# Moving the variance, root and shift of two layer norms to GpSimd in a fused attention and expert kernel

**Profile.** How to read it: one execution, slowest core, us unless ns; L and a number is a source line. 1 busy time by engine, 2 the same in 40 slices (tenths; PEclk the granted TensorE clock), 3 DMA queues, 4 the chain that set the end, 5 groups by cost and what they waited for, 6 DMA issues and landing times.

```text
span 2387.8 us, 43844 instructions
## 1 busy us (share of the span) xinstructions
PE 2093.3 (88%) x14528; PEld 1219.2 (51%) x14529; DVE 1434.9 (60%) x2432; ACT 1212.1 (51%) x1798; POOL 976.6 (41%) x1224
## 2 busy tenths in 40 slices
PE   4999999899998348999999898899899799979976
PEld 2455554454454124466556555544646666454454
DVE  4788888888985723346446554543645756444364
ACT  3687777777666212345445454433534655343354
POOL 2127788878877540132233332311412342130142
PEclk9999999999998669999999999999999899999988
DMA  5477776675763743678768774945876887774573
GB/s 134 114 196 175 167 182 155 170 194 151 174 149 88 194 123 98 152 178 220 188 159 201 205 197 116 274 121 149 213 198 160 204 212 199 191 197 133 145 170 80
DMA packets 557528, 401.42 MB, mean 168 GB/s; under 512 B 211030, under 2 KB 478422, under 8 KB 557456
## 3 DMA queue, kind: packets, MB, share of 16 engines
q1 hardware_dynamic: 512400, 328.45, 51.4%
q0 software_dynamic: 45056, 72.09, 14.2%
HBM read 310.94 MB, written 101.06 MB: 173 GB/s over the span
## 4 chain that ended last, share of the span: by engine, by line
PE 47%; issue 6%; DVE 4%; ACT 4%; another core or an unknown queue 2%; DMA 0%; POOL 0%; ACTq 0%; DVEq 0%; POOLq 0%
PE psum L1455 26%; PE psum L1464 17%; PE psum L1440 3%; ACT wdn L854 2%; DVE a L1233 2%; DVE xgt L1223 1%; ACT wgu L846 1%; DVE wgu L1145 1%; DVE apair L1240 0%; ACT ys L923 0%; DMA xg<-pairs,gslots 0%; POOL out_dram L748 0%; DVE wdn L1150 0%; POOL spare L718 0%
## 5 line engine op out<-in xcount | busy, mean ns | idle before, releaser
L1455 PE MATMUL psum<-xgt,wgu 128*128 128x256 f16 (+3 forms) x6144 | 877.6, 306 | 52.0 <-DVE wgu L1145 25.2
L1455 PEld LDWEIGHTS psum<-xgt,wgu 128*128 128x128 f16 x6144 | 560.1, 101 | 367.8 <-issue 36.1
L718 POOL TENSOR_TENSOR spare<-spare 128x1 f32<-128x1 f32 x160 | 95.9, 599 | 1038.0 <-PE psum L1464 496.4
L1464 PE MATMUL psum<-wdn,apair 128*128 128x512 f16 x1944 | 456.9, 386 | 58.5 <-ACT ys L923 36.3
L1007 DVE TENSOR_REDUCE mx<-psum 128x2 f32<-128x512 f32 x512 | 327.8, 684 | 97.1 <-PE psum L1314 82.8
L1233 DVE SCALAR_TENSOR_TENSOR a<-psum,sg 128x512 f32<-128x512 f32 x128 | 88.1, 688 | 434.3 <-PE psum L1455 379.1
L1223 DVE COPY xgt<-psum 128x1024 f16<-128x1024 f16 x256 | 167.9, 687 | 297.3 <-PE psum L1440 271.0
L923 ACT ACTIVATE ys<-psum,slots 128x512 f32<-128x512 f32 x256 | 162.6, 688 | 311.7 <-PE psum L1464 302.3
L1464 PEld LDWEIGHTS psum<-wdn,apair 128*128 128x128 f16 x1944 | 185.9, 99 | 262.6 <-DVE apair L1240 36.8
L667 POOL DMA_INDIRECT lists<-entry,dest x256 | 272.7, 1065 | 115.1 <-issue 70.3
L829 ACT ACTIVATE prob<-psum 128x512 f32<-128x512 f32 x512 | 277.2, 597 | 71.7 <-PE psum L1327 38.7
(11 more groups left out here) (148 smaller groups left out, 1902.3 us busy)
## 6 DMA issues: line engine op xcount, KB each, us to landing
wraw<-in_L_ffn_w_gate_up_dram SPq DMA_DIRECT2D x256, 512.0 KB
wraw<-in_L_ffn_w_down_dram SPq DMA_DIRECT2D x128, 512.0 KB
x<-in_x_dram SPq DMA_DIRECT2D x16, 1024.0 KB
qs<-qh SPq DMA_DIRECT2D x256, 64.0 KB
xr<-in_x_dram SPq DMA_DIRECT2D x16, 1024.0 KB
out_dram<-x SPq DMA_DIRECT2D x16, 1024.0 KB
pairs<-xs SPq DMA_DIRECT2D x16, 1024.0 KB
qs<-ql SPq DMA_DIRECT2D x128, 64.0 KB
```

Source lines behind the costliest of these rows:

```text
L1455: mm = pe.matmul(ps_gu[:, s, h, 0:nt * P], w[:, a, k, :], xgt[:, c, k, 0:nt * P], start=(k == 0 and (a, c) == (0, 0)), stop=(k == KB - 1 a ...
L1464: mm = pe.matmul(psum[:, Y_BANK[i] + n2, :], apair[:, o, k, c * P:(c + 1) * P], w[:, a, k, :], start=(k == 0 and (a, o) == (0, 0)), stop=( ...
```

**Timings so far.**

- time, median of 3 runs: 2396.45 us (2393.04 to 2401.93)
- profiled execution, its own time: 2389.48 us
- its span: 2387.8 us
- mean granted TensorE clock: 0.959 of full speed
- TensorE busy: 2093.3 us (88%)
- VectorE busy: 1434.9 us (60%)
- ScalarE busy: 1212.1 us (51%)
- GpSimd busy: 976.6 us (41%)

**Task.**

```python
def _layernorm(x, axis=-1, eps=1e-05):
    m = jnp.mean(x, axis=axis, keepdims=True)
    v = jnp.var(x, axis=axis, keepdims=True)
    return (x - m) / jnp.sqrt(v + eps)

# x: (16, 256, 1024), ctx_512: (16, 256, 256)
x = x + jnp.tanh(g_xattn[0]) * attention(_layernorm(x), ctx_512, ctx_512)   # head size 32, softmax over 256 keys
x = x + jnp.tanh(g_ffn[0]) * experts(_layernorm(x), w_cls, bias, w_gate_up, w_down)
```

**Patch.** GpSimd now makes the scaled variance, the root, the negated mean and the shift of both norms in one chain of four operations; VectorE signals it after the aggregations. The aggregations of the query norm move from the end of slot 0 to the first half of slot 1, GpSimd's part of it from slot 0, ahead of a maxima pair, to slot 1. On ScalarE the two query norm copies run in the second half of slot 2 and the first half of slot 3 (before: both halves of slot 2), and the high key halves in the first half of slot 2 (before: slot 3). VectorE's low key halves move from slot 4 to slot 6, and the transposing DMA of the first key half goes behind the query rows and the rows of maxima in SyncE's queue.

```diff
@@ -248,7 +248,6 @@
         setup_act = sem("setup_act")
         wc_t = sem("wc_t")
         var_ready = sem("var_ready")
-        rstd_ready = sem("rstd_ready")
         nmr_ready = sem("nmr_ready")
         xq_ready = sem("xq_ready")
         q_in = [sem("q_in0"), sem("q_in1")]
@@ -470,10 +469,11 @@
                 if on(b, 3):
                     load_x(b + 3)
                 if on(b, 2):
-                    turn_k(b + 2, par, 0)
                     q_rows(b + 2, par, 0)
                 if on(b, 1):
                     maxima_rows(b + 1, 1 - par, 0)
+                if on(b, 2):
+                    turn_k(b + 2, par, 0)
                 if on(b, 3):
                     load_c(b + 3)
                 if on(b, -1):
@@ -586,8 +586,12 @@
 
             def power(which, n):
 
+                scale = XS_SCALE ** -2
                 pool.wait_ge(var_ready, n)
-                pool.tensor_tensor(rstd[:, which], veps[:, which], half[:], ALU.pow).then_inc(rstd_ready, 1)
+                chain(pool.tensor_scalar(veps[:, which], mv[:, which, :, 1], scale, LN_EPS * scale, ALU.mult, ALU.add))
+                chain(pool.tensor_tensor(rstd[:, which], veps[:, which], half[:], ALU.pow))
+                chain(pool.tensor_scalar(nmr[:, which], mv[:, which, :, 0], -1.0, None, ALU.mult))
+                pool.tensor_tensor(nmr[:, which], nmr[:, which], rstd[:, which], ALU.mult).then_inc(nmr_ready, 1)
 
             def norm1(b):
                 power(0, nth_norm1(b))
@@ -677,12 +681,12 @@
                 for kv in range(KV):
                     if kv == 0 and on(b, -3) and not early(b):
                         picks(b - 3, 0)
-                    if kv == 0 and on(b, 2):
-                        norm1(b + 2)
                     if kv == 0 and on(b, 0):
                         max_pairs(b, 1)
                     if kv == 0 and on(b, -3) and not early(b):
                         picks(b - 3, 1)
+                    if kv == 1 and on(b, 2):
+                        norm1(b + 2)
                     if kv == 1 and on(b, -4) and not early(b):
                         scatter(b - 4, par, 14, 16, 8 * b + kv - 2)
                     if kv == 1 and on(b, -3) and not early(b):
@@ -858,10 +862,10 @@
                     if on(b, 0):
                         exps(b, kv, 0)
                     if kv == 2 and on(b, 2):
-                        norm_q(b + 2, 0)
-                    if kv == 3 and on(b, 2):
                         hi_k(b + 2, 0)
                         hi_k(b + 2, 2)
+                    if kv == 3 and on(b, 2):
+                        norm_q(b + 2, 1)
                     if kv == 4 and on(b, 2):
                         q_stack(b + 2, 1)
                     if kv == 5 and on(b, -1):
@@ -881,7 +885,7 @@
                     if kv == 2 and on(b, 0):
                         m_rows(b, 1)
                     if kv == 2 and on(b, 2):
-                        norm_q(b + 2, 1)
+                        norm_q(b + 2, 0)
                     if kv == 3 and on(b, 2):
                         q_stack(b + 2, 0)
                     if kv == 4 and on(b, -2):
@@ -971,19 +975,13 @@
                 for c in range(2):
                     tally.add(dve.bn_stats(stats[:, which, t, c], src[:, t, 512 * c:512 * c + 512]))
 
-            def norm_var(which, tally):
+            def norm_var(which, n, tally):
                 tally.wait()
+                if not (isinstance(n, int) and n == 1):
+                    dve.wait_ge(nmr_ready, n - 1)
                 carry_wait(tally)
-                for t in range(T2):
-                    tally.add(dve.bn_aggr(mv[:, which, t], stats[:, which, t]))
-                tally.wait()
-                scale = XS_SCALE ** -2
-                dve.tensor_scalar(veps[:, which], mv[:, which, :, 1], scale, LN_EPS * scale, ALU.mult, ALU.add).then_inc(var_ready, 1)
-
-            def norm_shift(which, n):
-                dve.wait_ge(rstd_ready, n)
-                dve.scalar_tensor_tensor(out=nmr[:, which], in0=mv[:, which, :, 0], scalar=-1.0, in1=rstd[:, which],
-                                         op0=ALU.mult, op1=ALU.mult).then_inc(nmr_ready, 1)
+                tally.add(dve.bn_aggr(mv[:, which, 0], stats[:, which, 0]))
+                dve.bn_aggr(mv[:, which, 1], stats[:, which, 1]).then_inc(var_ready, 1)
 
             def stats_q(b, t, tally):
                 dve.wait_ge(x1_in, 16 * (b + 1))
@@ -1127,7 +1125,7 @@
                 dve.wait_ge(entry_ready, b + 1)
 
 
-            N_A, N_OUT, N_R1, N_R2, N_W, N_R3 = 7, 1, 7, 26, 9, 8
+            N_A, N_OUT, N_R1, N_R2, N_W, N_R3 = 6, 1, 6, 26, 9, 8
 
             def own(b):
 
@@ -1167,12 +1165,14 @@
                         entries_b(b - 3, 1 - par, tally)
                     if kv == 0 and on(b, 2):
                         stats_q(b + 2, 0, tally)
+                    if kv == 1 and on(b, 2):
+                        norm_var(0, nth_norm1(b + 2), tally)
+                    if kv == 6 and on(b, 2):
+                        low_k(b + 2)
                     if kv == 3 and on(b, -1):
                         stats_x(b - 1, 0, tally)
-                    if kv == 4 and on(b, 2):
-                        low_k(b + 2)
                     if kv == 4 and on(b, -1):
-                        norm_var(1, tally)
+                        norm_var(1, nth_norm2(b - 1), tally)
                     if kv == 4 and on(b, -2):
                         router_a(b - 2, tally)
                     if kv == 5 and on(b, -2):
@@ -1188,15 +1188,10 @@
                         heads_out(b, kv - 3, tally)
                     if kv == 0 and on(b, 2):
                         stats_q(b + 2, 1, tally)
-                        norm_var(0, tally)
-                    if kv == 1 and on(b, 2):
-                        norm_shift(0, nth_norm1(b + 2))
                     if kv == 2 and on(b, -1):
                         residual(b - 1, tally)
                     if kv == 3 and on(b, -1):
                         stats_x(b - 1, 1, tally)
-                    if kv == 4 and on(b, -1):
-                        norm_shift(1, nth_norm2(b - 1))
                     if kv == 5 and on(b, -2):
                         router_i(b - 2, tally)
                     if kv >= 6 and on(b, -1):
```

**Effect.** The kernel now needs 0.75% more time.

| | before | after |
|---|---|---|
| time, median | 2392.42 us (2384.63 to 2401.93, 10 runs) | 2410.93 us (2407.85 to 2415.95, 10 runs) |
| ratio to before | | 1.0075, 95% interval 1.0061 to 1.009 |
| profiled execution: its own time, span | 2389.48 us, 2387.8 us | 2414.63 us, 2412.8 us |
| VectorE busy | 1434.9 us | 1417.8 us |
| GpSimd busy | 976.6 us | 992.5 us |

The change made the kernel slower by 0.75%, 18.5 us between the medians. In the profiled executions, whose spans differ by 25.0 us, the expert stage began 21.5 us later, so most of the loss lies in the attention stage.

The account below looks back on a forecast made before the run. The prediction took a full GpSimd to bound the attention stage: 1.8 to 2.3 us a step over about 13 saturated steps, 23 to 30 us, less about a third, gave about 18 us more: 2414 us, range 2388 to 2432.

Parts of the forecast that it names:

- a discount without support: Attention stage total: about a third taken off 23 to 30 us, as GpSimd's lateness is only partly passed on.
- a gain counted as nothing: Moved query norms and key halves: they keep their ScalarE time, so nothing was counted for them.
- GpSimd is full though it is busy only 80.7 of 100 us: Steady attention stretch: with scatters' idle time, about 95 of 100 us filled; small chain gaps fill most of the rest.
- An added operation costs 0.30 to 0.38 us, six cost 1.8 to 2.3: GpSimd's two norms per step: three more operations each, about 0.29 us plus 0.09 us chain gap, with no wait to hide them.
- The total costs 23 to 30 us, less a third that does not reach the end: Attention stage: added operations over about 13 saturated steps, less about a third, make about 18 us more.
- VectorE's relief: Attention stage: shift and small variance operation leave VectorE, about 1.3 us a step; the relieved engine gives some back.
- The moves count for nothing: Moved query norms and key halves: ScalarE time unchanged, 0 us counted.
- GpSimd hands its lateness on through the maxima pairs: GpSimd to TensorE: negated maxima pairs and low query halves come later; pairs already held TensorE 2.3 us in the stretch.

**Why the prediction was right, and what it missed.**

The prediction was 2414 us and slower; measured were 2410.93 us, 18.5 us more than before where it had forecast about 18. (It started from 2396.45 us, the median of three executions; the median of ten is 2392.42.) The main cause is the one that it named: **GpSimd had no free time in a step of the attention stage, and six more small operations per step, 1.76 us, made every step longer.** Putting the arithmetic alone on GpSimd, with no slot moved, gave a ratio of 1.0109 (1.0083 to 1.0135). Putting it back on VectorE, with every slot as moved, gave 0.9977 (0.996 to 0.9993). Six dummy operations at the end of GpSimd's step, on which nothing depends, gave 1.007 (1.0043 to 1.0097) on the unchanged kernel. That the loss came so close to the forecast is in part luck: a discount without support and a gain counted as nothing, both told below, nearly cancelled.

Point by point:

- *GpSimd is full though it is busy only 80.7 of 100 us.* Right. Most of the rest is the idle time ahead of each scatter, 0.40 us on average (56.6 us over 140), and 0.08 us ahead of each chained operation; in these gaps GpSimd does nothing else. With the change its busy share was again 81.15, and the mean of ten steps went from 46.56 to 48.29 us. The page Perfetto Trace Analysis of the Trainium skill (section "Identifying the Most-Contended Engine") takes the busy share as a fair measure of how close this engine is to its limit. This trace disagrees: VectorE at 87.79 us was busier, its work was made less, and six more operations on GpSimd at 80.7 us made the kernel slower.
- *An added operation costs 0.30 to 0.38 us, six cost 1.8 to 2.3.* Slightly too much: 195 to 241 ns and a gap of 0.08 us, 1.76 us for six. The mean step grew by 1.73 us; a single step grew by 2.2, but steps within one profile differ by a microsecond or more.
- *The total costs 23 to 30 us, less a third that does not reach the end.* The first half held: with the arithmetic alone moved the kernel took 24.6 us more, by the interval of its ratio 20 to 32. The discount, which makes 16 to 20 us of it, was wrong as argued: no clear sign was seen that the others absorb the delay, nor that VectorE's relief comes back. What lowered the sum was the moves.
- *The moves count for nothing.* This step missed. With the arithmetic left on VectorE they gain 0.23%, about 7 us. Which of them does it was not tried. With +1.09% for the arithmetic they give +0.86%, beside 0.75% measured for both.
- *GpSimd hands its lateness on through the maxima pairs.* Right for this kernel: TensorE's wait for them grew from 0.9 to 18.9 us in 400 us. As a mechanism it was told too narrowly. With the dummies at the end of the step the wait for the pairs stayed at 0.4 us and the loss was about as large, and it was VectorE and ScalarE that waited longer, for root and shift (1.1 to 4.1 and 2.1 to 6.1 us). With one scatter moved behind the pair the wait for the pairs fell to 6.7 us and the ratio stayed at 1.0074. The wait shows where the engines meet and not what the time is made of.

What the prediction did not see is that something else holds the step nearly as long once GpSimd's total is lowered; one stretch of GpSimd's work is the candidate. From the first low query half of slot 3 to the maxima pair of slot 5 GpSimd works in one go, with the second norm in between, and the change lengthened this stretch from 10.4 to 11.2 us. With six other operations of GpSimd left out in slot 6, 2.1 us a step, its total was no larger than before, and yet the ratio came back only to 1.0033 (1.0022 to 1.0044), with GpSimd idle ahead of the stretch. Moving one scatter out of the stretch as well brought it to 0.9983 (0.9969 to 0.9996). Moving the scatter alone, with the total still full, changed nothing: 1.0074 (1.0057 to 1.0091). So the full step sets the time of the changed kernel, and the place of that scatter would have kept part of the loss had the step had room. That it does so through the length of the stretch is argued and not shown: TensorE's wait at its end rose from 12.6 to 14.9 us when the scatter was moved.

Open: with the routing weights moved to VectorE as well, GpSimd had plenty of room, and the ratio was 1.0105 (1.0081 to 1.0129). It was 1.008 (1.0058 to 1.0103) with the stretch shortened to 7.4 us, where TensorE no longer waited for the pairs. So in the second of these kernels neither GpSimd's total nor the stretch sets the time. That VectorE, with more work than before, is the bound there was only argued.

**What to carry to other kernels.**

Before work goes to an engine with a low busy share, add up its busy time and the idle time ahead of its operations by what ended it: where the busy time and the idle time that ends by issue or by the engine itself fill the stretch (80.7 and about 14 of 100 us here), the engine is full. A dummy load on the engine, whose results nothing waits for, tests this in one run, and leaving out as much work elsewhere helps to tell whether the total or one place in the step is the bound. The engine on which the waits show up only marks the place of the handover, and can change while the time stays.

**What the runs showed of the hardware.**

In these kernels GpSimd's work is stretched while VectorE runs an operation with two operands in SBUF. The timeline of the kernel before:

```profile
428.47 2.35 DVE L1023 SCALAR_TENSOR_TENSOR x<-at,tg_at,xr 128x2048 f32<-128x2048 f32 x1
...
428.90 2.04 POOL L653 TENSOR_SCALAR dest<-picked 128x16 int32<-128x16 f32 x1
```

The tiny conversion `dest` takes 2.04 us and ends 0.12 us after VectorE's residual; where no such operation runs beside it, it takes 0.28 us. In the changed kernel it escapes, and the scatter ahead of it is caught instead (same view, two places of it):

```profile
433.47 2.35 DVE L1021 SCALAR_TENSOR_TENSOR x<-at,tg_at,xr 128x2048 f32<-128x2048 f32 x1
...
434.11 2.69 POOL L671 DMA_INDIRECT lists<-entry,dest  x1 [0.59 <-issue]
```

```profile
467.43 1.22 DVE L1031 TENSOR_TENSOR xs<-xn,xs 128x1024 f16<-128x1024 f32 x1
467.52 2.09 POOL L671 DMA_INDIRECT lists<-entry,dest  x1 [0.80 <-POOL coef L637]
```

The first scatter ends 0.98 us after VectorE's operation, the second 0.96 us after it, and a scatter alone takes 0.97 us: it looks as if it starts its work only when VectorE is through. In both traces, from 150 to 760 us, all 32 scatters of over 1.25 us begin while such an operation runs and end 0.83 to 0.98 us after it. A scatter that began before the operation is not held: in the kernel before one of 0.97 us began at 427.86 us and ran on beside the residual of 428.47. There were 10 of the long ones before and 22 after, while `dest` fell from 1466 to 276 ns on average (200 to 740 us), so the stall moved and was not removed. The page SBUF — State Buffer of the Trainium skill (section "Who interferes with whom") says that a VectorE instruction with two SBUF inputs contends with GpSimd's reads, and the trace agrees for `dest`. It infers that such an operation leaves GpSimd's making of DMA descriptors alone. These indirect scatters are held all the same; they read their offsets from SBUF, and whether it is this read or the making of the descriptors that waits, the traces do not separate.
